# Context rows of the second layer weighed by one plain product per key tile

## What was changed

The split of `cx` and of the turned probabilities goes: ScalarE's copies `take_cx_hi`, GpSimd's subtractions into `cx_lo`, and VectorE's `take_chunk_lo` are removed, ScalarE copies the turned probabilities as float32 into `c_pt`, and `weigh_chunk` makes one float32 product per key tile. The products that open two row banks read another tile, of the same shape in columns.

```diff
@@ -247,8 +247,6 @@
 
 
         cx = at("cx", PREG + 16384, [P, KT, CD])
-        cx_lo = at("cx_lo", PREG + 16384, [P, KT, CD], F32R)
-        cx_hi = at("cx_hi", KREG + 16384, [P, KT, CD], F32R)
         cw_q = at("cw_q", KREG, [P, KD, D])
         cw_kt = at("cw_kt", VREG + 24576, [P, KD, CD])
         c_q = at("c_q", ot_x_at, [P, KD, P])
@@ -263,8 +261,7 @@
         c_ot = at("c_ot", VREG + 6656, [P, KC, P])
         bias_v = at("bias_v", VREG + 8192, [P, D])
         c_p = at("c_p", KREG + 40960, [P, KEYS])
-        c_pt_hi = at("c_pt_hi", KREG + 49152, [P, KT, P], F32R)
-        c_pt_lo = at("c_pt_lo", KREG + 57344, [P, KT, P], F32R)
+        c_pt = at("c_pt", KREG + 49152, [P, KT, P])
 
 
         aw_q = at("aw_q", VREG + 12288, [P, KD, D])
@@ -587,11 +584,6 @@
             for k in range(KD):
                 ins = pool.tensor_tensor(cw_q[:, k, :], cw_q[:, k, :], cwq_nmean[:, :], ALU.add)
             ins.then_inc(cwq_pool, 1)
-            for i in range(4):
-                here = slice(4 * i, 4 * i + 4)
-                pool.wait_ge(cxhi_done, i + 1)
-                pool.tensor_tensor(cx_lo[:, here, :], cx[:, here, :], cx_hi[:, here, :].bitcast(F32), ALU.subtract
-                                   ).then_inc(cxlo_done, 1)
             for d in range(KC):
                 pool.wait_ge(out_summed, CWV_SUMMED + d)
                 link(centre(cw_v[:, d, 0:D], cw_v[:, d, D:D + 1]))
@@ -786,13 +778,6 @@
             inverse_deviation(1)
 
 
-            def take_cx_hi(i):
-
-                copy(cx_hi[:, 4 * i:4 * i + 4, :], cx[:, 4 * i:4 * i + 4, :]).then_inc(cxhi_done, 1)
-
-            act.wait_ge(cx_in, 32)
-            take_cx_hi(0)
-            take_cx_hi(1)
             inverse_root(2)
             act.wait_ge(norm_rstd, 3)
             act.wait_ge(z_done, 1)
@@ -808,7 +793,6 @@
             copy(f_xt[:, 0:2, :, :], by_pair_of_copies(5)).then_inc(f_act, 1)
             act.wait_ge(f_ps, FSELT_PS)
             copy(f_selt[:, :], PS[:, 3, 0:P]).then_inc(f_act, 1)
-            take_cx_hi(2)
             for i, bank in enumerate((4, 0)):
                 act.wait_ge(f_ps, (FQK0_PS, FQK1_PS)[i])
                 copy(f_qk[:, HALVES[i]], PS[:, bank, 0:W]).then_inc(f_act, 1)
@@ -837,7 +821,6 @@
             act.activation(rstd[:, :], rstd[:, :], ACT.Exp, scale=-0.5).then_inc(norm_rstd, 1)
             act.wait_ge(cq_ps, CQ_DEVIATION_PS)
             copy(deviation_b[:, :], PS[:, 1, 0:P]).then_inc(norm_rstd, 1)
-            take_cx_hi(3)
             act.wait_ge(norm_rstd, 5)
             for d in range(KC):
                 act.wait_ge(c_ps, d + 1)
@@ -847,19 +830,19 @@
                 act.activation(c_p[:, j * CH:(j + 1) * CH], PS[:, 4 + j, :], ACT.Exp, scale=rstd[:, 0:1], bias=c_nb[:, j:j + 1],
                                accum_out=c_sum[:, j:j + 1]).then_inc(cexp_done, 1)
 
-            def take_chunk_hi(j):
+            def take_chunk(j):
                 act.wait_ge(cpt_ps, j + 1)
-                copy(c_pt_hi[:, TPC * j:TPC * (j + 1), :], by_tile(j, TPC)).then_inc(cpt_act, 1)
+                copy(c_pt[:, TPC * j:TPC * (j + 1), :], by_tile(j, TPC)).then_inc(cpt_act, 1)
 
             for j in range(NCH - 1):
                 chunk_exponentials(j)
-            take_chunk_hi(0)
+            take_chunk(0)
             chunk_exponentials(NCH - 1)
-            take_chunk_hi(1)
+            take_chunk(1)
             act.wait_ge(cleast_done, 1)
             act.activation(c_weight[:, :], c_nb_all[:, :], ACT.Exp, scale=-1.0, bias=c_nb_least[:, 0:1]).then_inc(cweight_done, 1)
-            take_chunk_hi(2)
-            take_chunk_hi(3)
+            take_chunk(2)
+            take_chunk(3)
             act.wait_ge(bias_added, 2)
             lay_rows(4, 0, 7)
             lay_rows(4, 1, 8)
@@ -1270,11 +1253,6 @@
                 link(dve.tensor_reduce(c_max4[:, j:j + 1], PS[:, 4 + j, :], AX.X, ALU.max, negate=True))
                 dve.tensor_scalar(c_nb[:, j:j + 1], c_max4[:, j:j + 1], rstd[:, 0:1], None, ALU.mult).then_inc(cmax_done, 1)
 
-            def take_chunk_lo(j):
-                here = slice(TPC * j, TPC * (j + 1))
-                dve.wait_ge(cpt_act, j + 1)
-                low(c_pt_lo[:, here, :], by_tile(j, TPC), c_pt_hi[:, here, :]).then_inc(cpt_dve, 1)
-
             def add_chunk(j):
 
                 dve.wait_ge(co_ps, j + 1)
@@ -1298,9 +1274,7 @@
             link(dve.reciprocal(c_rinv[:, :], c_tot[:, :]))
             link(dve.tensor_scalar(c_weight[:, :], c_weight[:, :], c_rinv[:, 0:1], None, ALU.mult))
             link(add_chunk(0))
-            take_chunk_lo(2)
             link(add_chunk(1))
-            take_chunk_lo(3)
             dve.wait_ge(abias_in, 48)
             dve.tensor_reduce(out_mean[:, :], bias_out[:, :], AX.X, ALU.add).then_inc(out_summed, 1)
             link(add_chunk(2))
@@ -1588,7 +1562,7 @@
             def open_rows(i, c, spare=ct_hi):
 
                 width = W + 2 if i == 4 and c else W
-                mm(PS[:, ROW_BANKS[i][c], 0:width], spare[:, 0, 0:P], spare[:, 0, 0:width], True, False).then_inc(opened_ps, 1)
+                mm(PS[:, ROW_BANKS[i][c], 0:width], spare[:, 0, 0:P], flat(spare[:, :, :])[:, 0:width], True, False).then_inc(opened_ps, 1)
 
             def output_product(slices):
                 if slices[0] == 0:
@@ -1903,12 +1877,10 @@
                 ins.then_inc(cpt_ps, 1)
 
             def weigh_chunk(j):
-                pe.wait_ge(cxlo_done, j + 1)
-                pe.wait_ge(cpt_dve, j + 1)
+                pe.wait_ge(cpt_act, j + 1)
                 for t in range(TPC):
                     i = TPC * j + t
-                    ins = split_mm(PS[:, 4 + j, 0:CD], lambda _: c_pt_hi[:, i, :], lambda _: c_pt_lo[:, i, :],
-                                   lambda _: cx_hi[:, i, :], lambda _: cx_lo[:, i, :], 1, t == 0, t == TPC - 1)
+                    ins = mm(PS[:, 4 + j, 0:CD], c_pt[:, i, :], cx[:, i, :], t == 0, t == TPC - 1)
                 ins.then_inc(co_ps, 1)
 
             chunk_scores(0)
@@ -1918,14 +1890,15 @@
             turn_chunk_probs(0)
             chunk_scores(NCH - 1)
             turn_chunk_probs(1)
+            pe.wait_ge(cx_in, 32)
             weigh_chunk(0)
             turn_chunk_probs(2)
             weigh_chunk(1)
             turn_chunk_probs(3)
             weigh_chunk(2)
-            pe.wait_ge(cpt_dve, NCH)
-            open_rows(4, 0, cx_hi)
-            open_rows(4, 1, cx_hi)
+            pe.wait_ge(cpt_act, NCH)
+            open_rows(4, 0, c_qk_hi)
+            open_rows(4, 1, c_qk_hi)
             weigh_chunk(3)
             def turn_context_output(d):
                 pe.wait_ge(co_done, d + 1)
```

More of the change, by code:

```diff
@@ L393, in perceiver_program @@
         FGATE_DONE, FXT1_DONE, FKT0_DONE, FQM0_DONE, FKT1_DONE, FQM1_DONE = range(1, 7)
-        wk_ps, wk_done, cxhi_done, cxlo_done = (sem(n) for n in ("wk_ps", "wk_done", "cxhi_done", "cxlo_done"))
+        wk_ps, wk_done = (sem(n) for n in ("wk_ps", "wk_done"))
         c_ps = sem("c_ps")
@@ L404, in perceiver_program @@
             sem(n) for n in ("cqk_hi_done", "cqk_lo_done", "cqb_done"))
-        cs_ps, cmax_done, cexp_done, cpt_ps, cpt_act, cpt_dve = (
-            sem(n) for n in ("cs_ps", "cmax_done", "cexp_done", "cpt_ps", "cpt_act", "cpt_dve"))
+        cs_ps, cmax_done, cexp_done, cpt_ps, cpt_act = (
+            sem(n) for n in ("cs_ps", "cmax_done", "cexp_done", "cpt_ps", "cpt_act"))
         cleast_done, cweight_done = sem("cleast_done"), sem("cweight_done")
@@ L1287, in _ @@
                 chunk_maximum(j)
-            take_chunk_lo(0)
             chunk_maximum(NCH - 1)
@@ L1292, in _ @@
             dve.tensor_reduce(c_nb_least[:, :], c_nb_all[:, :], AX.X, ALU.min).then_inc(cleast_done, 1)
-            take_chunk_lo(1)
             dve.wait_ge(cexp_done, NCH)
```

## What the kernel has to compute

```python
q = jnp.einsum('bqd,dh->bqh', query, Wq) + bq          # query: layernorm(x), 128 x 512
k = jnp.einsum('bkd,dh->bkh', key, Wk) + bk            # key = value = ctx_768, 2048 x 384
v = jnp.einsum('bkd,dh->bkh', value, Wv) + bv
scores = jnp.einsum('bqh,bkh->bqk', q, k)
weights = jax.nn.softmax(scores, axis=-1)
return jnp.einsum('bqk,bkh->bqh', weights, v)
```

## Where the time went without the edit

| | |
|---|---|
| time, median of 3 runs | 253.36 us |
| the profiled execution's own time | 253.5 us |
| its span, slowest core | 251.8 us |
| spans of the 8 cores | 250.7 to 251.8 us |
| granted TensorE clock, every core | 1.000 of full speed |
| TensorE (PE) busy | 241.7 us, 96% |
| weight loads (PEld) busy | 196.9 us, 78% |
| VectorE (DVE) busy | 137.4 us, 55% |
| ScalarE (ACT) busy | 121.1 us, 48% |
| GpSimd (POOL) busy | 52.3 us, 21% |
| DMA | 35.59 MB, mean 141 GB/s |
| chain that ended last | PE 86%, DVE 7%, ACT 4%, issue 2% |

### Profiler output for the unedited kernel

The page is one execution under the profiler, slowest core; times in us unless marked ns, Lnnn a source line. Parts: engine busy times, 40 slices in busy tenths (PEclk is TensorE's granted clock), DMA queues, the critical chain, the costliest instruction groups (busy, mean ns, idle before and its releaser), DMA issues.

```text
span 251.8 us, 4501 instructions; the slowest of 8 cores (250.7 to 251.8 us)
## 1 busy us (share of the span) xinstructions
PE 241.7 (96%) x1783; PEld 196.9 (78%) x1783; DVE 137.4 (55%) x288; ACT 121.1 (48%) x284; POOL 52.3 (21%) x67
## 2 busy tenths in 40 slices
PE   7999999999999999999999999889999998999995
PEld 7878889888888788888887877666689787794762
DVE  0469363837045777666724496454457464347342
ACT  2168356356253667777734443861341432466210
POOL 1000600000000000000460406049909601243000
PEclk9999999999999999999999999999999999999999
DMA  5995700000000400099499976062008989999800
GB/s 132 254 315 77 236 0 4 1 0 0 3 0 0 167 0 3 11 268 297 117 295 315 265 231 213 3 193 98 3 1 277 310 179 285 274 251 279 287 3 10
DMA packets 24037, 35.59 MB, mean 141 GB/s; under 512 B 4208, under 2 KB 10432, under 8 KB 24016
## 3 DMA queue, kind: packets, MB, share of 16 engines
q1 hardware_dynamic: 23584, 34.52, 46.6%
q10 hardware_dynamic: 432, 0.79, 1.0%
HBM read 35.24 MB, written 0.07 MB: 140 GB/s over the span
## 4 chain that ended last, share of the span: by engine, by line
PE 86%; DVE 7%; ACT 4%; issue 2%; POOL 0%; DVEq 0%; POOLq 0%; ACTq 0%
PE PS L1415 72%; PE PS L1440 11%; PE PS L2058 3%; ACT c_p L847 1%; DVE c_pt_lo L980 1%; DVE bn L953 1%; DVE c_max L1270 1%; DVE negmax L1016 0%; ACT c_pt_hi L627 0%; DVE a_p L1360 0%; DVE a_p L1359 0%; DVE a_dot L1344 0%; ACT probs L684 0%; DVE gate_junk L1173 0%; DVE ct_lo L980 0%
## 5 line engine op out<-in xcount | busy, mean ns | idle before, releaser
L980 DVE TENSOR_TENSOR kst<-PS,kst 64x512 fp32r<-64x512 f32 x32 | 22.0, 689 | 23.4 <-ACT kst L627 22.8
L627 ACT ACTIVATE kst<-PS 64x512 fp32r<-64x512 f32 x32 | 19.0, 594 | 12.9 <-PE PS L1415 12.4
L684 ACT ACTIVATE probs<-PS,negmax 128x512 f32<-128x512 f32 x32 | 21.6, 686 | 4.9 <-DVE negmax L1019 4.9
L569 POOL CAST gwv_hi<-gwv 128x512 fp32r<-128x512 f32 x4 | 2.4, 611 | 90.8 <-DMA gwo<-in_L_attn_Wo 90.8
L1016 DVE TENSOR_REDUCE negmax<-PS 128x1 f32<-128x1024 f32 x16 | 19.2, 1219 | 2.0 <-PE PS L1415 2.0
L1415 PE MATMUL PS<-wkv_hi,ct_hi 128*128 128x512 f32 x48 | 19.1, 397 | 0.0
L1415 PE MATMUL PS<-wkv_lo,ct_hi 128*128 128x512 f32 x48 | 18.7, 390 | 0.0
L1415 PE MATMUL PS<-wkv_hi,ct_lo 128*128 128x512 f32 x48 | 18.7, 390 | 0.0
L1415 PE MATMUL PS<-ct_hi,wkv_hi 128*128 128x512 f32 x48 | 18.0, 396 | 0.3 <-DVE wkv_lo L980 0.3
L1440 PE MATMUL PS<-ident,probs 128*128 128x128 f32 x128 | 18.0, 273 | 0.0
L1415 PE MATMUL PS<-ct_lo,wkv_hi 128*128 128x512 f32 x48 | 17.9, 394 | 0.0
(11 more groups left out here) (378 smaller groups left out, 525.8 us busy)
## 6 DMA issues: line engine op xcount, KB each, us to landing
e_val<-in_L_ffn_values SPq DMA_DIRECT2D x4, 1024.0 KB, 13.2
cx<-in_ctx SPq DMA_DIRECT2D x2, 1536.0 KB, 11.3
ctx_in<-in_ctx SPq DMA_DIRECT2D x3, 768.0 KB, 8.3
wq_x<-in_L_xattn_Wq SPq DMA_DIRECT2D x1, 1024.0 KB, 14.1
wo_x<-in_L_xattn_Wo SPq DMA_DIRECT2D x1, 1024.0 KB, 6.5
gwv<-in_L_attn_Wv SPq DMA_DIRECT2D x1, 1024.0 KB, 7.9
gwg<-in_L_attn_Wg SPq DMA_DIRECT2D x1, 1024.0 KB, 12.4
gwo<-in_L_attn_Wo SPq DMA_DIRECT2D x1, 1024.0 KB, 14.3
```

The source lines that it names most:

```text
L627: return act.activation(out_ap, in_ap, ACT.Copy, scale=scale)
L684: act.activation(probs[:, j, :], PS[:, j, :], ACT.Exp, bias=negmax[:, n:n + 1], accum_out=sums[:, n, j:j + 1]).then_inc(exp_done, 1)
L980: return dve.tensor_tensor(out_ap, full, high.bitcast(F32), ALU.subtract)
```

## A guess before measuring

TensorE's stream was taken to bound the stage: 1.7 to 2.3 us for plain products, less 1.0 for the removed wait, plus 0.1 for drain, about +1.0 us on 253.36. Forecast 254.3 us, within 253.3 and 255.2.

## Timing with the edit

Run time stayed within half a per cent, up by 0.46%.

The kernel after the change took 254.46 us as the median of 9 runs, against 253.69 us for the kernel before in the runs beside it; the ratio is 1.0046 with a 95% interval from 1.0028 to 1.0065, so the change costs 0.7 to 1.6 us, 1.2 us at the middle. Four of the nine runs of the kernel before were slow ones of 263.7 to 264.7 us, and the ratio compares fast runs alone, whose median before was 253.36 us. The profiled execution after took 254.46 us, with a span of 252.7 us on its slowest core, against 251.8 us.

The account below looks back on a forecast made before the run.

Parts of the forecast that it names:

- TensorE's own stream sets the time of this stage: From the second layer's scores to the last weighed row, TensorE's stream has almost no gaps, so its gains or losses set time.
- The price of the plain product: TensorE's weighing: a chunk takes 2.6 to 2.7 us instead of 2.16, adding 1.7 to 2.3 us over four chunks.
- A longer drain of the last record: End of TensorE's weighing: the last record drains about 0.1 us longer.
- What the removed wait gives back: First two weighings: no wait for VectorE's low part, so starts 0.35 us behind turns, not 0.88 and 0.81; 1.0 us back.
- The two large terms: TensorE's weighings: plain float32 products add 1.7 to 2.3 us; removing the wait for VectorE's low part gives back 1.0 us.
- the work removed from ScalarE and GpSimd ahead of the stage is worth nothing: ScalarE's four high-part copies and GpSimd's four subtractions lie off the path; nothing expected upstream from removing them.
- The prediction's strongest way to the other side: Through 160 to 192 us, removed GpSimd and ScalarE passes had slowed VectorE and TensorE; some 1.2 us return, giving 253.1 us.

## Afterwards

### Why the prediction was right, and where its terms were off

The main cause of the result is the form of the product. The stage in question runs from the start of the second chunk's turns (the four transposes of its probabilities on TensorE) to VectorE's first 128x128 piece of the last sum `c_o`. TensorE bounds it, and weighing the four key tiles of a chunk takes TensorE 2.59 us with one plain float32 product per tile, where three reduced-precision products per tile took 2.16 us. With no wait for VectorE in either, the plain form makes the stage 1.93 us longer: 12.15 us after the change against 10.22 us in a kernel that keeps the 48 reduced-precision products but leaves out VectorE's low part of the turned probabilities and TensorE's wait for it. That low part and its wait, which the change also takes away, had cost the kernel before 0.91 us (11.13 against 10.22 us); 1.93 - 0.91 = 1.02 us stays, and the timed ratio says 0.7 to 1.6 us.

Point by point:

- The premise that TensorE's own stream sets the time of this stage held. After the change the chain that ended last is TensorE alone from 200.92 to 212.82 us, and all that follows only starts later: the rest of the program took 39.8 us, where it had taken 39.9. The granted clock was 1.00 in every stretch read of the stage, before and after, so it has no part in the difference.
- The price of the plain product was put at 2.6 to 2.7 us for a chunk, worked out from a 512-column float32 product of a later stage, and so at 1.7 to 2.3 us more for the four chunks. A chunk measured 2.59 us, at the lower edge: its eight records follow each other at 2.58 / 8 = 0.32 us, which is the 512-column records' 0.43 us times 384/512. Against the kernel before, the four weighings took 0.43, 0.43, 0.42 and 0.49 us more, 1.77 us in all. The Trainium skill, in "FP8 and Floating Point Precision", section TensorE Precision Notes, says that true FP32 makes four passes through the array, one for each pairing of high and low halves. By that rule a plain product is four passes where the split makes three products. The trace agrees in direction and nearly in size: 0.645 us for a plain product against 3 x 0.174 = 0.52 us for the three is 1.24 times as much, where four against three of equal length would be 1.33; a reduced-precision product took 0.174 us, and a quarter of a plain one is 0.161 us.
- A longer drain of the last record was put at 0.1 us. This step failed: a record lasts 0.16 us beyond the start of the next in both forms (0.486 less 0.322 us, and 0.334 less 0.174 us). That the last weighing cost 0.06 us more than the others goes with a difference in the kernel before: the first product behind turns took 0.25 us until the next started, the first of the last weighing, which has no turns before it, 0.17 us.
- What the removed wait gives back was put at 1.0 us, by counting an unhindered weighing as starting 0.35 us behind its turns. This step failed in size. That lag is the one of the reduced-precision products; the float32 form starts 0.43 us behind its turns, and does so in the third weighing too, which had no wait before. The first three weighings started 0.88, 0.81 and 0.35 us behind their turns before the change and 0.43 us behind after it, which gives back 0.45 + 0.38 - 0.08 = 0.75 us.
- The terms of the forecast add up to 0.8 to 1.4 us, of which it took 1.0 us; the trace has 1.77 - 0.75 = 1.02 us. The total came out this near because the weighings were priced some 0.2 us too high in the middle of their range and the drain 0.1 us, while the wait was priced 0.25 us too high with the other sign. That these misses cancel is luck.
- The two large terms were added as if independent. They aren't: the same wait costs 0.91 us beside the three reduced-precision products and 0.51 us beside the plain one (with VectorE's pass and its wait put back there, the stage took 12.66 us), because a longer first weighing covers VectorE's second pass. Taken one after the other they give the result in either order, 1.93 - 0.91 or 1.53 - 0.51 us; both priced in the kernel before, 1.53 - 0.91 us, they would give 0.62 us.
- That the work removed from ScalarE and GpSimd ahead of the stage is worth nothing held. With ScalarE's four copies and GpSimd's four subtractions put back, read by nothing, the kernel took 254.69 us and the ratio to the kernel before was 1.0044, against 1.0046 without them; the stretch ahead of the weighing kept its 41.1 us. The prediction's strongest way to the other side, that without this work 1.2 us come back ahead of the stage, is ruled out by this.

### What to carry to other kernels

Splitting float32 operands into high and low parts and making three reduced-precision products was cheaper here for the matrix engine than one plain float32 product (0.52 against 0.645 us for 384 columns). A simpler program that drops the split pays on the engine that is the bottleneck and saves on engines that had time to spare, so count the saved work only where a wait for it stood on the chain. When a change removes a wait and lengthens the work around it, price the wait again beside the longer work, since that work may have covered it.

### What the runs showed that was not expected

- A plain float32 product behind turns starts 0.08 us later than a reduced-precision one behind the same turns (0.43 against 0.35 us), with no wait on either.
- VectorE's first pass of 0.69 us over a chunk of turned probabilities held up more in the kernel before than the first weighing. It also stood ahead of the last chunk's maximum: ScalarE's copy of the second chunk's turned probabilities began 203.20 - 200.81 = 2.39 us behind the second turns, and 202.72 - 200.77 = 1.95 us behind them without the passes. No run leaves out the first pass alone, so its share of the second wait stays open. Leaving all the passes out made the kernel 0.6 to 1.4 us faster, 0.91 us in the stage.
